# A graph layer on one core: x loaded in its natural order, the first adjacency tiles loaded from the start

## The chip, the cores and the metric

The kernel runs on one core of a Trainium2 chip. The core has five engines with a queue of instructions each: TensorE (PE), which multiplies matrices, VectorE (DVE), ScalarE (ACT), GpSimd (POOL) and SyncE (SP). They are ordered among each other by semaphores alone. Sixteen DMA engines move data between device memory and the on-chip memories. SP and ACT issue transfers on hardware queues, GpSimd on a software queue. The metric is the device time of one execution in microseconds (us).

## The reference

What is computed, cut to what matters. N is 8192 rows and D is 128 features; the adjacency matrix is 8192 x 8192 floats, 256 MB:

```python
sim = tanh(adj * adj)
filt = sim * (adj > 0)
vals, idx = top_k(filt, 350)              # a row keeps its 350 largest entries
new_adj = zeros.at[rows, idx].set(vals)
h2 = tanh(x @ W_proj + b_proj)
feat = relu(new_adj @ (h2 @ W_gcn) + b_gcn)
out = layernorm(x + feat)
```

## The kernel before

**The main part.** The output rows are taken in 16 groups of 512 (`GROUPS`), each group's adjacency columns in 8 chunks of 1024 (`CHUNKS`), so there are 128 chunks, numbered k. Two chunks are loaded together as a wide tile n of 4 MB by `load_wide` (line 606): 16 transfers of 256 KB, issued by POOL, into `a_tiles`, a ring of three slots. Wide tile 0 holds chunks 0 and 1, tile 1 chunks 2 and 3, and so on. A chunk then goes through these steps:

- DVE cuts the negative values (line 333) and ACT squares (line 390); for chunks 0 and 1, and for every eighth, DVE does both in one instruction (line 331);
- PE folds the squared chunk (line 521) for a count of its nonzero entries, which ACT takes for two chunks at a time (line 407);
- DVE turns the chunk by 32x32 blocks into `t_tiles`, a ring of four slots (`turn`, line 335);
- ACT takes the tanh of the turned chunk in place (`filter`, line 412);
- PE multiplies it by 1024 rows of g = tanh(x W_proj + b_proj) W_gcn, in 16 passes that add into a 128 x 512 accumulator (line 532).

At the end of a group come a relu, a turn back and the layer norm. The counts show at the end whether a row may have more than 350 nonzero entries; only then does a slow exact branch run, which takes no part here.

**The setup.** Before any product, g has to be there for all 8192 rows. It is made in 16 steps of 512 rows. In step s PE transposes 512 rows of x (line 488), ACT copies them out of PSUM (line 427); PE multiplies by W_proj two steps later (line 497, `PRE_BEHIND`), ACT takes the tanh into `h2_t` (line 435); PE multiplies by W_gcn four steps behind the transposes (line 505, `G_BEHIND`), and ACT copies g over the x that it was made from (line 439). Each engine goes through its instructions in the order in which they are written.

**What orders the start.** SP issues everything small: the unit matrix, x as 8 chunks of four transfers to 32 partitions each (line 252), the weights and the constants between them. POOL holds wide tiles 0 and 1 back until chunk 4 of x is in (line 611), and tile 2 until the last product of the setup (line 613), because the setup keeps its buffers `x_t` and `h2_t` in the third slot of `a_tiles`. On ACT the tanh of chunk 0 stands inside the setup, in step 12, and that of chunk 1 at its end (`head_steps`, line 421). DVE's first instruction waits for the constants (line 296).

Of the kernel before, what the change touches and what calls it, by code (L numbers as in the profile page):

```python
# [9 lines left out]
ACT = mybir.ActivationFunctionType  # L10
# [15 lines left out]
FOLD_ROWS = 4  # L26
FOLDS = 128 // FOLD_ROWS
ON_VECTOR = 8
PRE_BEHIND, G_BEHIND = 2, 4
HEAD = 2  # L30
LEAD = 2
STEP_BITS = 30
# [2 lines left out]
def build(nc, x, adj, w_proj, b_proj, w_gcn, b_gcn, eye, same_row, same_fold, fold, out):  # L35
# [15 lines left out]
    with ctx:  # L51
# [36 lines left out]
        over_i = sb("over_i", [1, 1], I32)  # L88


        x_all = g_sb
        x_t = a_tiles[:, A_RING - 1, 0:4, :]
        h2_t = a_tiles[:, A_RING - 1, 4:8, :]


        acc = ctx.enter_context(nc.psum_tensor("acc", [D, 2, GROUP], F32))
# [3 lines left out]
        eye_loaded = sem("eye_loaded")  # L100
        weights_loaded = sem("weights_loaded")
        consts_loaded = sem("consts_loaded")
        x_chunk_loaded = [sem(f"x_chunk_loaded{c}") for c in range(CHUNKS)]
        xt_ready = sem("xt_ready")
        xt_copied = sem("xt_copied")
        pre_ready = sem("pre_ready")
# [135 lines left out]

        @block.sync
        def _(sp):
            sp.dma_start(eye_sb[:, :], eye).then_inc(eye_loaded, 16)

            def load_x_chunk(c):

                w, u = divmod(c, 2)
                for q in range(4):  # L250
                    at = w * WIDE + q * RUN + u * QUARTER
                    sp.dma_start(x_all[32 * q:32 * q + 32, c, :, :],  # L252
                                 x[at:at + QUARTER, :].rearrange("(b r) d -> r b d", r=32))\
                        .then_inc(x_chunk_loaded[c], 16)

            for c in range(CHUNKS):
                load_x_chunk(c)
                if c == 1:
                    for dst, src in ((wp_sb[:, :], w_proj), (bp_sb[:, :], b_proj.rearrange("(d a) -> d a", a=1)),
                                     (wg_sb[:, :], w_gcn)):  # L260
                        sp.dma_start(dst, src).then_inc(weights_loaded, 16)
                if c == 3:
                    for dst, src in ((bg_sb[:, :], b_gcn.rearrange("(d a) -> d a", a=1)), (fold_sb[:, :], fold),
                                     (same_row_sb[:, :], same_row), (same_fold_sb[:, :], same_fold)):
                        sp.dma_start(dst, src).then_inc(consts_loaded, 16)

            for g in range(GROUPS):
                if g >= 1:
                    sp.wait_ge(y_ready, g + 2)
                sp.dma_start(x_sb[:, :].rearrange("p (t d) -> p t d", t=TILES), x_rows[GROUPS - 1 - g])\  # L270
                    .then_inc(x_loaded, 16)
                if g >= 1:
                    sp.wait_ge(o_ready, g)
                    sp.dma_start(out_rows[GROUPS - g], o_sb[:, :].rearrange("p (t d) -> p t d", t=TILES))\
                        .then_inc(o_stored, 16)
            sp.wait_ge(o_ready, GROUPS)
            sp.dma_start(out_rows[0], o_sb[:, :].rearrange("p (t d) -> p t d", t=TILES)).then_inc(o_stored, 16)

            sp.wait_ge(flag_ready, 1)
            over = sp.value_load(over_i[0:1, 0:1])  # L280
            with sp.If(over > 0):
                adj_tiles = adj.rearrange("(t p) n -> t p n", p=D)
                x_tiles = x.rearrange("(t p) d -> t p d", p=D)
                with sp.Fori(0, ROW_TILES) as t:
                    sp.wait_ge(e_out, t + 1)
                    sp.dma_start(e_a, adj_tiles[bass.ds(t, 1)].rearrange("a p n -> (a p) n")).then_inc(e_loaded, 16)
                    sp.dma_start(x_sb[:, 0:D], x_tiles[bass.ds(t, 1)].rearrange("a p n -> (a p) n"))\
                        .then_inc(e_loaded, 16)
                    sp.dma_start(x_sb[:, D:2 * D], b_gcn.rearrange("(a d) -> a d", a=1).broadcast_to([D, D]))\
                        .then_inc(e_loaded, 16)  # L290
# [3 lines left out]
        def _(dve):  # L294
# [40 lines left out]
            def turn(k):  # L335
                wait_squared(dve, k)
                dve.wait_ge(used, k + 1)
                V.transpose(t_tiles[:, k % T_RING, :].rearrange("p (b i r) -> p i b r", i=STRIPS, r=32),  # L338
                            a_chunk(k).rearrange("p i (b r) -> p i b r", r=32)).then_inc(turned, 1)

# [42 lines left out]
        @block.scalar  # L383
        def _(act):
            S = nc.scalar
            act.sem_inc(f_counted, 2)

            def square(k):
# [29 lines left out]


            g_flat = g_sb[:, :, :, :].rearrange("p c b d -> p (c b d)")  # L420
            head_steps = (X_STEPS - 4, X_STEPS + G_BEHIND - 1)
            for s in range(X_STEPS + G_BEHIND):
                if s < X_STEPS:
                    act.wait_ge(xt_ready, s + 1)
                    if s >= 4:
                        act.wait_ge(pre_ready, s - 3)
                    S.activation(x_t[:, s % 4, :], work[:, s % 3, :], ACT.Copy).then_inc(xt_copied, 1)  # L427
                m = s - PRE_BEHIND
                if 0 <= m < X_STEPS:
                    if m == 0:  # L430
                        act.wait_ge(weights_loaded, 48)
                    act.wait_ge(pre_ready, m + 1)
                    if m >= 4:
                        act.wait_ge(g_ready, m - 3)
                    S.activation(h2_t[:, m % 4, :], work[:, 3 + m % 3, :], ACT.Tanh, bias=bp_sb[:, :]).then_inc(h2_ready, 1)  # L435
                m = s - G_BEHIND
                if m >= 0:
                    act.wait_ge(g_ready, m + 1)
                    S.activation(g_flat[:, m * GROUP:(m + 1) * GROUP], acc[:, m % 2, :], ACT.Copy).then_inc(g_copied, 1)
                if s in head_steps:  # L440
                    filter(head_steps.index(s))
            act.wait_ge(consts_loaded, 64)

            for k in range(ALL):
# [30 lines left out]
        def _(pe):  # L475
# [3 lines left out]
            pe.wait_ge(eye_loaded, 16)  # L479
            for s in range(X_STEPS + G_BEHIND):  # L480
                if s < X_STEPS:
                    if s * TILES % BLOCKS == 0:
                        pe.wait_ge(x_chunk_loaded[s * TILES // BLOCKS], 64)
                    if s >= 3:
                        pe.wait_ge(xt_copied, s - 2)
                    for t in range(TILES):
                        c, b = divmod(s * TILES + t, BLOCKS)
                        ins = T.transpose(work[:, s % 3, t * D:(t + 1) * D], x_all[:, c, b, :], eye_sb[:, :])  # L488
                    ins.then_inc(xt_ready, 1)
                m = s - PRE_BEHIND  # L490
                if 0 <= m < X_STEPS:
                    if m == 0:
                        pe.wait_ge(weights_loaded, 48)
                    pe.wait_ge(xt_copied, m + 1)
                    if m >= 3:
                        pe.wait_ge(h2_ready, m - 2)
                    T.matmul(work[:, 3 + m % 3, :], wp_sb[:, :], x_t[:, m % 4, :], start=True, stop=True)\  # L497
                        .then_inc(pre_ready, 1)
                m = s - G_BEHIND
                if m >= 0:  # L500
                    pe.wait_ge(h2_ready, m + 1)
                    if m >= 2:
                        pe.wait_ge(g_copied, m - 1)
                    for n in range(TILES):
                        ins = T.matmul(acc[:, m % 2, n * D:(n + 1) * D], h2_t[:, m % 4, n * D:(n + 1) * D],  # L505
                                       wg_sb[:, :], start=True, stop=True)
                    ins.then_inc(g_ready, 1)
            pe.wait_ge(consts_loaded, 64)
            pe.wait_ge(g_copied, X_STEPS)
# [78 lines left out]
        def _(pool):  # L588
# [17 lines left out]
            def load_wide(n):  # L606

                g, w = divmod(n, WIDES)
                strips = adj[(GROUPS - 1 - g) * GROUP:(GROUPS - g) * GROUP, :].rearrange("(i c) n -> c i n", c=32)
                if n < A_RING - 1:  # L610
                    pool.wait_ge(x_chunk_loaded[CHUNKS // 2], 64)
                elif n == A_RING - 1:
                    pool.wait_ge(g_ready, X_STEPS)
                else:
                    done = 2 * (n - A_RING + 1)
                    if done <= LAST:
                        pool.wait_ge(folded, done)
                    else:
                        pool.wait_ge(a_counted, TILES * (done - LAST))
                    pool.wait_ge(turned, done)  # L620
                for j in range(4):
                    for q in (0, 2, 1, 3):
                        at = w * WIDE + q * RUN
                        pool.dma_start(a_tiles[32 * q + j:32 * q + 32:4, n % A_RING, :, :],  # L624
                                       strips[j::4, :, at:at + RUN]).then_inc(a_loaded[n % A_RING], 16)
# [49 lines left out]
```

## Time and profile before

| what | value |
|---|---|
| median of 3 runs | 1060.56 us (1060.09 to 1061.55) |
| the profiled execution | 1061.04 us, its span 1059.3 us |
| PE busy in the span | 96% |
| ACT busy | 90% |
| DVE busy | 88% |
| DMA, mean over the span | 267 GB/s |

The span runs from the first to the last instruction of the profiled execution; 1.7 us of its time lie outside. A busy share is an average over stages: here the setup (the first 63 us) and the main part differ, so rows of single stretches are read below. In rows of waits, what stands in brackets is how long the engine was idle just before and what ended that.

### The profile page before, as it was taken

What the parts mean: (1) busy time and instruction counts of PE and PEld (TensorE: products, weight loads), DVE (VectorE), ACT (ScalarE), POOL (GpSimd) and SP (SyncE); (2) the same over time, 40 slices, a digit from 0 to 9 for tenths busy, and PEclk for the clock granted to TensorE, in tenths of its full rate; (3) what the DMA queues carried; (4) which work ended last, traced back from release to release, by engine and by line L of the source; (5) the groups of instructions that cost most, each with busy time, mean ns of one, the idle gap of its engine ahead of it and who ended that gap; (6) DMA issues with size and microseconds to landing.
All of it is one profiled execution on the core that took longest, in us unless ns stands there. A gap on an engine that the chain in (4) does not pass through costs nothing.

```text
span 1059.3 us, 9131 instructions
## 1 busy us (share of the span) xinstructions
PE 1019.8 (96%) x3301; PEld 432.9 (41%) x3301; DVE 930.9 (88%) x458; ACT 954.8 (90%) x482; POOL 809.1 (76%) x1075
## 2 busy tenths in 40 slices
PE   7498999999999999999999999999999999999995
PEld 5353344444444344444444444444444444444432
DVE  0549989999998989999898999989899998989992
ACT  5488999999999898999989898998989899899993
POOL 3368789979887888888788888978788797879301
PEclk9799999999999999999999999999999999999998
DMA  9959898979888897988889798888979888888601
GB/s 210 290 191 320 296 307 265 315 258 316 297 280 278 275 315 237 309 294 266 280 281 315 236 309 287 275 276 278 313 242 309 281 283 276 275 304 269 228 1 32
DMA packets 174256, 282.58 MB, mean 267 GB/s; under 512 B 83456, under 2 KB 108672, under 8 KB 174208
## 3 DMA queue, kind: packets, MB, share of 16 engines
q0 software_dynamic: 147456, 269.03, 75.8%
q1 hardware_dynamic: 26752, 12.93, 4.9%
q8 instruction: 28, 0.46, 0.2%
q14 instruction: 20, 0.16, 0.0%
HBM read 277.17 MB, written 4.19 MB: 266 GB/s over the span
## 4 chain that ended last, share of the span: by engine, by line
PE 79%; DVE 9%; ACT 3%; issue 3%; DMA 2%; POOL 2%; SPq 1%; ACTq 0%; POOLq 0%; DVEq 0%
PE acc L532 72%; PE work L521 6%; DVE t_tiles L338 4%; DVE a_tiles L331 3%; DMA a_tiles<-in_adj 2%; ACT t_tiles L412 2%; POOL a_tiles L624 2%; ACT a_tiles L390 1%; SPq L252 1%; DVE a_tiles L333 1%; PE acc L540 1%; PE acc L505 1%; PE work L497 0%; DMA g_sb<-in_x 0%; ACT work L407 0%
## 5 line engine op out<-in xcount | busy, mean ns | idle before, releaser
L532 PE MATMUL acc<-t_tiles,g_sb 128*128 128x512 f32 x2048 | 911.3, 598 | 4.8 <-ACT t_tiles L412 4.8
L624 POOL DMA_DIRECT2D a_tiles<-in_adj x1024 | 744.3, 735 | 190.7 <-PE work L521 92.2
L338 DVE STREAM_TRANSPOSE t_tiles<-a_tiles 128x4096 f32<-128x4096 f32 x128 | 568.0, 4438 | 48.3 <-ACT a_tiles L390 48.1
L532 PEld LDWEIGHTS acc<-t_tiles,g_sb 128*128 128x128 f32 x2048 | 379.0, 190 | 490.9 <-issue 482.0
L412 ACT ACTIVATE t_tiles<-t_tiles 128x4096 f32<-128x4096 f32 x128 | 462.2, 3611 | 66.5 <-DVE t_tiles L338 66.1
L390 ACT ACTIVATE a_tiles<-a_tiles 128x4096 f32<-128x4096 f32 x105 | 378.9, 3609 | 2.9 <-DVE a_tiles L333 2.9
L333 DVE TENSOR_SCALAR a_tiles<-a_tiles 128x4096 f32<-128x4096 f32 x105 | 237.5, 2262 | 5.2 <-DMA a_tiles<-in_adj 5.2
L331 DVE SCALAR_TENSOR_TENSOR a_tiles<-a_tiles 128x4096 f32<-128x4096 f32 x23 | 100.8, 4381 | 24.0 <-DMA a_tiles<-in_adj 24.0
L521 PE MATMUL work<-a_tiles,fold_bf 128*32 128x512 bf16 x960 | 75.8, 392 | 2.7 <-ACT a_tiles L390 1.9
L600 POOL TENSOR_TENSOR o_sb<-y_sb,mean 128x512 f32<-128x512 f32 x15 | 32.9, 2193 | 39.1 <-DVE var_eps L325 38.8
L407 ACT ACTIVATE work<-work 128x1024 f32<-128x1024 f32 x60 | 60.5, 1008 | 0.0
L521 PEld LDWEIGHTS work<-a_tiles,fold_bf 128*32 128x32 bf16 x960 | 14.6, 94 | 84.2 <-issue 77.6
L400 ACT ACTIVATE junk<-a_tiles 128x1024 bf16<-128x1024 f32 x32 | 33.4, 1044 | 2.8 <-DVE a_tiles L331 2.7
L497 PE MATMUL work<-a_tiles,wp_sb 128*128 128x512 f32 x32 | 19.6, 697 | 14.2 <-ACT a_tiles L427 14.2
L305 DVE TENSOR_TENSOR y_sb<-acc,x_sb 128x512 f32<-128x512 f32 x16 | 10.9, 682 | 15.5 <-PE acc L540 15.5
L505 PEld LDWEIGHTS acc<-wg_sb,a_tiles 128*128 128x128 f32 x128 | 17.6, 201 | 7.8 <-issue 7.1
L488 PE MATMUL work<-eye_sb,g_sb 128*128 128x128 f32 x64 | 11.3, 311 | 6.6 <-DMA g_sb<-in_x 6.6
L505 PE MATMUL acc<-wg_sb,a_tiles 128*128 128x128 f32 x128 | 17.5, 284 | 0.0
L604 POOL TENSOR_TENSOR o_sb<-o_sb,rstd 128x512 f32<-128x512 f32 x15 | 15.6, 1041 | 1.2
L417 ACT ACTIVATE feat<-acc,bg_sb 128x512 f32<-128x512 f32 x16 | 10.8, 674 | 5.3 <-PE acc L532 5.3
L435 ACT ACTIVATE a_tiles<-work,bp_sb 128x512 f32<-128x512 f32 x16 | 11.1, 691 | 5.0 <-PE work L497 4.9
L602 POOL TENSOR_TENSOR rstd<-var_eps,minus_half 128x4 f32<-128x4 f32 x15 | 15.5, 1035 | 0.0
(36 smaller groups left out, 107.6 us busy)
## 6 DMA issues: line engine op xcount, KB each, us to landing
a_tiles<-in_adj POOLq DMA_DIRECT2D x1024, 256.0 KB, 4.7
g_sb<-in_x SPq DMA_DIRECT2D x32, 128.0 KB, 3.4
x_sb<-in_x SPq DMA_DIRECT2D x16, 256.0 KB, 2.8
out_dram<-o_sb SPq DMA_DIRECT2D x16, 256.0 KB, 2.7
eye_sb<-in_eye SPq DMA_DIRECT2D x1, 64.0 KB, 1.8
wp_sb<-in_L_gnn_W_proj SPq DMA_DIRECT2D x1, 64.0 KB, 3.2
wg_sb<-in_L_gnn_W_gcn SPq DMA_DIRECT2D x1, 64.0 KB, 3.3
same_row_sb<-in_same_row SPq DMA_DIRECT2D x1, 64.0 KB, 2.8
```

The costliest lines, as they stand in the source:

```text
L331: V.scalar_tensor_tensor(a, a, 0.0, a, ALU.max, ALU.mult).then_inc(squared_v, 1)
L333: V.tensor_scalar(a, a, 0.0, None, ALU.max).then_inc(cut_ready, 1)
L338: V.transpose(t_tiles[:, k % T_RING, :].rearrange("p (b i r) -> p i b r", i=STRIPS, r=32), a_chunk(k).rearrange("p i (b r) -> p i b r", r= ...
L390: S.activation(a_chunk(k), a_chunk(k), ACT.Square).then_inc(squared_s, 1)
L400: S.activation(junk[:, t % 2], a_chunk(k)[:, t * many:(t + 1) * many, :], ACT.Sign, accum_out=a_count[:, c, t:t + 1]).then_inc(a_counted, 1)
L407: S.activation(sums, sums, ACT.Sign, accum_out=f_count[:, k // 2:k // 2 + 1]).then_inc(f_counted, 1)
L412: S.activation(t, t, ACT.Tanh).then_inc(filtered, 1)
L505: ins = T.matmul(acc[:, m % 2, n * D:(n + 1) * D], h2_t[:, m % 4, n * D:(n + 1) * D], wg_sb[:, :], start=True, stop=True)
L521: ins = T.matmul(work[32 * w:32 * w + 32, k % 4, :], fold_bf[:, :], upper[:, 2 * s:2 * s + 2, low:low + QUARTER, 1], start=(s < 4), stop=( ...
L532: ins = T.matmul(acc[:, g % 2, :], g_sb[:, c, b, :], t_tiles[:, k % T_RING, b * GROUP:(b + 1) * GROUP], start=(c == 0 and b == 0), stop=(c ...
L600: G.tensor_tensor(o, y, mean[:, :].unsqueeze(2).broadcast_to([D, TILES, D]), ALU.subtract)\
L624: pool.dma_start(a_tiles[32 * q + j:32 * q + 32:4, n % A_RING, :, :], strips[j::4, :, at:at + RUN]).then_inc(a_loaded[n % A_RING], 16)
```

## The change

- x goes to all 128 partitions in its natural order (row 128 t + p on partition p): four transfers of 256 KB for the first quarter, then three of 1 MB. Each has a semaphore of its own.
- The unit matrix and the weights are issued by ACT; the constants by SP behind all of x. SP's first load for a layer norm waits for the setup's last projection.
- POOL waits for nothing before wide tiles 0, 1 and 2.
- `x_t` lies in four buffers that the layer norm uses later, `h2_t` in the fourth slot of `t_tiles`, written in the order in which the adjacency's columns lie. DVE's turn of chunk 3, the first into that slot, waits for the setup's last product.
- The product with W_gcn is 7 steps behind the transposes, and waits for the four tanh of its quarter.
- The tanh of chunks 0 and 1 stand behind the whole setup.

```diff
-PRE_BEHIND, G_BEHIND = 2, 4
+PRE_BEHIND, G_BEHIND = 2, 7
...
-        x_all = g_sb
-        x_t = a_tiles[:, A_RING - 1, 0:4, :]
-        h2_t = a_tiles[:, A_RING - 1, 4:8, :]
+        x_all = g_sb[:, :, :, :].rearrange("p (w u) b d -> p w (u b) d", u=2)
+        x_t = (feat, y_sb, o_sb, x_sb)
+        h2_t = t_tiles[:, T_RING - 1, :].rearrange("p (s m q r) -> p s m q r", s=2, q=4, r=32)
...
+            for q in range(4):
+                at = q * GROUP
+                sp.dma_start(x_all[:, 0, q * TILES:(q + 1) * TILES, :],
+                             x[at:at + GROUP, :].rearrange("(t p) d -> p t d", p=D)).then_inc(x_first_loaded[q], 16)
+            for w in range(1, WIDES):
+                sp.dma_start(x_all[:, w, :, :], x[w * WIDE:(w + 1) * WIDE, :].rearrange("(t p) d -> p t d", p=D))\
+                    .then_inc(x_wide_loaded[w - 1], 16)
+            for dst, src in ((bg_sb[:, :], b_gcn.rearrange("(d a) -> d a", a=1)), (fold_sb[:, :], fold),
+                             (same_row_sb[:, :], same_row), (same_fold_sb[:, :], same_fold)):
+                sp.dma_start(dst, src).then_inc(consts_loaded, 16)
+
+            sp.wait_ge(pre_ready, X_STEPS)
...
+                if k == T_RING - 1:
+                    dve.wait_ge(g_ready, X_STEPS)
                 V.transpose(t_tiles[:, k % T_RING, :].rearrange("p (b i r) -> p i b r", i=STRIPS, r=32),
...
-                if s in head_steps:
-                    filter(head_steps.index(s))
+            for k in range(HEAD):
+                filter(k)
...
                 m = s - G_BEHIND
                 if m >= 0:
-                    pe.wait_ge(h2_ready, m + 1)
+                    w, n = divmod(m, 4)
+                    pe.wait_ge(h2_ready, 4 * w + 4)
...
-                if n < A_RING - 1:
-                    pool.wait_ge(x_chunk_loaded[CHUNKS // 2], 64)
-                elif n == A_RING - 1:
-                    pool.wait_ge(g_ready, X_STEPS)
-                else:
+                if n >= A_RING:
```

On POOL's queue the first loads of the adjacency stood like this before (the names in brackets are the semaphores that an instruction waits for):

```order
L590 MEMSET minus_half 128x4
L624 DMA a_tiles<-in_adj 8x16x512 [waits x_chunk_loaded4,half_set]
L624 DMA a_tiles<-in_adj 8x16x512 x15
L624 DMA a_tiles<-in_adj 8x16x512 [waits x_chunk_loaded4]
L624 DMA a_tiles<-in_adj 8x16x512 x15
L624 DMA a_tiles<-in_adj 8x16x512 [waits g_ready]
```

With the change, 48 transfers follow the first small instruction of POOL:

```order
L591 MEMSET minus_half 128x4
L621 DMA a_tiles<-in_adj 8x16x512 [waits half_set]
L621 DMA a_tiles<-in_adj 8x16x512 x47
L621 DMA a_tiles<-in_adj 8x16x512 [waits turned,folded]
L621 DMA a_tiles<-in_adj 8x16x512 x15
```

The three wide tiles no longer wait for x or for the setup; the fourth waits for the main part, as before.

On ACT's queue the setup's 13th step and its end stood like this before (`a_tiles<-work` is the copy of transposed x, with `bp_sb` the tanh of h2, `g_sb<-acc` the copy of g, `t_tiles<-t_tiles` the tanh of an adjacency chunk):

```order
L439 ACTIVATE g_sb<-acc 128x512 [waits g_ready]
L412 ACTIVATE t_tiles<-t_tiles 128x4096 [waits turned]
L427 ACTIVATE a_tiles<-work 128x512 [waits pre_ready,xt_ready]
...
L435 ACTIVATE a_tiles<-work,bp_sb 128x512 [waits g_ready,pre_ready]
L439 ACTIVATE g_sb<-acc 128x512 [waits g_ready] x3
L412 ACTIVATE t_tiles<-t_tiles 128x4096 [waits turned]
L390 ACTIVATE a_tiles<-a_tiles 128x16x256 [waits cut_ready,consts_loaded]
```

The end of the setup on the same queue, with the change:

```order
L432 ACTIVATE t_tiles<-work,bp_sb 128x16x32 [waits g_ready,pre_ready]
L437 ACTIVATE g_sb<-acc 128x512 [waits g_ready] x6
L409 ACTIVATE t_tiles<-t_tiles 128x4096 [waits turned] x2
L387 ACTIVATE a_tiles<-a_tiles 128x16x256 [waits cut_ready,consts_loaded]
L387 ACTIVATE a_tiles<-a_tiles 128x16x256 [waits cut_ready]
```

The tanh of chunk 0 has left the middle of the setup, and both first tanh stand behind its last copy.

On PE's queue, with the change, the transposes of the setup's 13th step stand like this, between the products of the steps before:

```order
L497 MATMUL work<-y_sb,wp_sb 128x512 [waits h2_ready,xt_copied]
L507 MATMUL acc<-wg_sb,t_tiles 128x128 [waits g_copied,h2_ready]
L507 MATMUL acc<-wg_sb,t_tiles 128x128 x3
L488 MATMUL work<-eye_sb,g_sb 128x128 [waits xt_copied,x_wide_loaded3]
L488 MATMUL work<-eye_sb,g_sb 128x128 x3
L497 MATMUL work<-o_sb,wp_sb 128x512 [waits h2_ready,xt_copied]
```

They wait for the last quarter of x as a whole, and the products of earlier rows that stand behind them wait with them.

## Rows read from the trace of the kernel before

**Rows 1.** Page, part 1: busy time, share of the span, instructions.

```profile
PE 1019.8 (96%) x3301; PEld 432.9 (41%) x3301; DVE 930.9 (88%) x458; ACT 954.8 (90%) x482; POOL 809.1 (76%) x1075
```

**Rows 2.** Windows: length, busy us of PE, PEld, DVE, ACT, POOL; granted clock, DMA.

```profile
40.30:52.30 12.00, 0.00 (x0) 0.00 (x0) 11.97 (x3) 4.09 (x3) 0.00 (x0) 0.50 0.79 263
52.30:57.40 5.10, 5.04 (x12) 3.16 (x13) 5.10 (x3) 4.29 (x9) 0.00 (x0) 0.50 0.00 0
...
200.00:400.00 200.00, 200.00 (x641) 81.97 (x641) 186.37 (x90) 191.08 (x83) 168.46 (x219) 1.00 0.86 289
```

**Rows 3.** Timeline, setup and first product: start, us, engine, line, operation [idle before].

```profile
17.65 19.09 POOL L624 DMA_DIRECT2D a_tiles<-in_adj  x32 [16.79 <-DMA g_sb<-in_x]
...
30.98 0.60 PE L488 MATMUL work<-eye_sb,g_sb 128*128 128x128 f32 x4
...
33.17 0.60 PE L488 MATMUL work<-eye_sb,g_sb 128*128 128x128 f32 x4
...
39.27 4.43 DVE L331 SCALAR_TENSOR_TENSOR a_tiles<-a_tiles 128x4096 f32<-128x4096 f32 x1 [24.02 <-DMA a_tiles<-in_adj]
...
48.21 3.62 ACT L412 ACTIVATE t_tiles<-t_tiles 128x4096 f32<-128x4096 f32 x1 [14.24 <-DVE t_tiles L338]
...
52.36 2.07 PE L497 MATMUL work<-a_tiles,wp_sb 128*128 128x512 f32 x2 [14.22 <-ACT a_tiles L427]
...
57.52 1.05 PE L505 MATMUL acc<-wg_sb,a_tiles 128*128 128x128 f32 x8
...
59.27 2.96 PE L505 MATMUL acc<-wg_sb,a_tiles 128*128 128x128 f32 x24
...
62.27 0.60 ACT L439 ACTIVATE g_sb<-acc 128x512 f32<-128x512 f32 x1 [0.42 <-PE acc L505]
...
63.99 7.13 PE L532 MATMUL acc<-t_tiles,g_sb 128*128 128x512 f32 x16
```

**Rows 4.** DMA queues, 18 to 20 us: packets, MB, share of 16 engines.

```profile
q1 hardware_dynamic: 928, 0.45, 122.1%
```

**Rows 5.** DMA queues, 24 to 32 us.

```profile
q0 software_dynamic: 935, 1.83, 81.9%
q1 hardware_dynamic: 930, 0.46, 24.6%
```

**Rows 6.** DMA queues, 20 to 24 us.

```profile
q0 software_dynamic: 365, 0.58, 62.2%
q1 hardware_dynamic: 755, 0.36, 47.8%
```

**Rows 7.** DMA queues, 30 to 32 us.

```profile
q0 software_dynamic: 294, 0.55, 84.8%
q1 hardware_dynamic: 247, 0.12, 21.3%
```

**Rows 8.** DMA queues, 1.8 to 3.4 us.

```profile
q1 hardware_dynamic: 694, 0.33, 72.0%
```

**Rows 9.** DMA queues, 36 to 38 us.

```profile
q0 software_dynamic: 341, 0.70, 104.6%
```

**Rows 10.** Timeline of ACT in the main part, one stretch.

```profile
193.15 3.60 ACT L390 ACTIVATE a_tiles<-a_tiles 128x4096 f32<-128x4096 f32 x1
196.65 3.60 ACT L412 ACTIVATE t_tiles<-t_tiles 128x4096 f32<-128x4096 f32 x1
200.16 1.00 ACT L407 ACTIVATE work<-work 128x1024 f32<-128x1024 f32 x1
...
201.19 0.67 ACT L417 ACTIVATE feat<-acc,bg_sb 128x512 f32<-128x512 f32 x1
```

**Rows 11.** Timeline of PE: the product of chunk 10.

```profile
146.05 7.13 PE L532 MATMUL acc<-t_tiles,g_sb 128*128 128x512 f32 x16
```

**Rows 12.** Groups by line, DVE: count, busy us, mean ns, idle before.

```profile
L338 DVE STREAM_TRANSPOSE t_tiles<-a_tiles 128x4096 f32<-128x4096 f32 x128 | 568.0, 4438 | 48.3 <-ACT a_tiles L390 48.1
L333 DVE TENSOR_SCALAR a_tiles<-a_tiles 128x4096 f32<-128x4096 f32 x105 | 237.5, 2262 | 5.2 <-DMA a_tiles<-in_adj 5.2
```

More of the change, by code:

```diff
@@ L102, in build @@
         consts_loaded = sem("consts_loaded")
-        x_chunk_loaded = [sem(f"x_chunk_loaded{c}") for c in range(CHUNKS)]
+        x_first_loaded = [sem(f"x_first_loaded{q}") for q in range(4)]
+        x_wide_loaded = [sem(f"x_wide_loaded{w}") for w in range(1, WIDES)]
         xt_ready = sem("xt_ready")
@@ L244, in _ @@
         def _(sp):
[L245 to L265, printed above, removed]
+            for q in range(4):
[9 more added lines that the diff above has]
+            sp.wait_ge(pre_ready, X_STEPS)
             for g in range(GROUPS):
@@ L385, in _ @@
             S = nc.scalar
+            act.dma_start(eye_sb[:, :], eye).then_inc(eye_loaded, 16)
+            for dst, src in ((wp_sb[:, :], w_proj), (bp_sb[:, :], b_proj.rearrange("(d a) -> d a", a=1)),
+                             (wg_sb[:, :], w_gcn)):
+                act.dma_start(dst, src).then_inc(weights_loaded, 16)
             act.sem_inc(f_counted, 2)
@@ L420, in _ @@
             g_flat = g_sb[:, :, :, :].rearrange("p c b d -> p (c b d)")
-            head_steps = (X_STEPS - 4, X_STEPS + G_BEHIND - 1)
             for s in range(X_STEPS + G_BEHIND):
@@ L426, in _ @@
                         act.wait_ge(pre_ready, s - 3)
-                    S.activation(x_t[:, s % 4, :], work[:, s % 3, :], ACT.Copy).then_inc(xt_copied, 1)
+                    S.activation(x_t[s % 4][:, :], work[:, s % 3, :], ACT.Copy).then_inc(xt_copied, 1)
                 m = s - PRE_BEHIND
                 if 0 <= m < X_STEPS:
+                    w, q = divmod(m, 4)
                     if m == 0:
@@ L432, in _ @@
                     act.wait_ge(pre_ready, m + 1)
-                    if m >= 4:
-                        act.wait_ge(g_ready, m - 3)
-                    S.activation(h2_t[:, m % 4, :], work[:, 3 + m % 3, :], ACT.Tanh, bias=bp_sb[:, :]).then_inc(h2_ready, 1)
+                    if w >= 2:
+                        act.wait_ge(g_ready, 4 * (w - 1))
+                    S.activation(h2_t[:, w % 2, :, q, :], work[:, 3 + m % 3, :].rearrange("p (m r) -> p m r", r=32),
+                                 ACT.Tanh, bias=bp_sb[:, :]).then_inc(h2_ready, 1)
                 m = s - G_BEHIND
@@ L481, in _ @@
                 if s < X_STEPS:
-                    if s * TILES % BLOCKS == 0:
-                        pe.wait_ge(x_chunk_loaded[s * TILES // BLOCKS], 64)
+                    w, q = divmod(s, 4)
+                    if w == 0:
+                        pe.wait_ge(x_first_loaded[q], 16)
+                    elif q == 0:
+                        pe.wait_ge(x_wide_loaded[w - 1], 16)
                     if s >= 3:
@@ L486, in _ @@
                     for t in range(TILES):
-                        c, b = divmod(s * TILES + t, BLOCKS)
-                        ins = T.transpose(work[:, s % 3, t * D:(t + 1) * D], x_all[:, c, b, :], eye_sb[:, :])
+                        ins = T.transpose(work[:, s % 3, t * D:(t + 1) * D], x_all[:, w, q * TILES + t, :], eye_sb[:, :])
                     ins.then_inc(xt_ready, 1)
@@ L496, in _ @@
                         pe.wait_ge(h2_ready, m - 2)
-                    T.matmul(work[:, 3 + m % 3, :], wp_sb[:, :], x_t[:, m % 4, :], start=True, stop=True)\
+                    T.matmul(work[:, 3 + m % 3, :], wp_sb[:, :], x_t[m % 4][:, :], start=True, stop=True)\
                         .then_inc(pre_ready, 1)
@@ L500, in _ @@
                 if m >= 0:
-                    pe.wait_ge(h2_ready, m + 1)
+                    w, n = divmod(m, 4)
+                    pe.wait_ge(h2_ready, 4 * w + 4)
                     if m >= 2:
                         pe.wait_ge(g_copied, m - 1)
-                    for n in range(TILES):
-                        ins = T.matmul(acc[:, m % 2, n * D:(n + 1) * D], h2_t[:, m % 4, n * D:(n + 1) * D],
-                                       wg_sb[:, :], start=True, stop=True)
+                    for b in range(TILES):
+                        rows = h2_t[:, w % 2, n * TILES + b, :, :].rearrange("p q r -> p (q r)")
+                        ins = T.matmul(acc[:, m % 2, b * D:(b + 1) * D], rows, wg_sb[:, :], start=True, stop=True)
                     ins.then_inc(g_ready, 1)
```

## The prediction

> **What bounds the kernel now.** I read the page's busy shares first: PE is busy for 96% of the span, with ACT at 90% close behind [rows 1]. The windows by stage show where the missing 4% are. From 200 to 400 us PE is busy for all 200.00 us [rows 2], so in the main part whatever starts the products earlier or later moves the end by as much. The place to look is the setup, in the timeline [rows 3]. There PE goes through a step in 2.19 us (transposes at 30.98 and at 33.17), stops at about 38 us and goes on at 52.36, after 14.22 us that ended with ACT's copy of x: ACT stood in the first tanh of an adjacency chunk, which waited 14.24 us for DVE's turn of it, as DVE had waited 24.02 us for the first wide tile. That tile was issued from 17.65 us, behind x. The stop costs a second time: PE's granted clock is 0.50 (1.2 GHz) from 40.30 to 57.40 us, while PE does its first 5.04 us of work, against 1.00 (2.4 GHz) in the main part [rows 2]. The setup's last copy ends at 62.27 + 0.60 = 62.87 us, and the first product starts at 63.99 [rows 3].
>
> **What the end follows.** Call t the time at which the last copy of g ends. Behind t, ACT sets the pace: the kernel needs 11 tanh and 10 squares on ACT before the product of chunk 10, at 3.5 us from one to the next (193.15, 196.65, 200.16), with 5 counts of 1.03 (200.16 to 201.19) and a relu of 0.67 [rows 10]: 73.7 + 5.2 + 0.7 = 79.6 us (with 3.51 for each). DVE's turns (4.44) and cuts (2.26) [rows 12] make ACT wait twice in this order, about 1.1 us for the turn of chunk 2 and 2.0 for that of chunk 7, and a fold of some 0.6 stands ahead of the product: it starts at about t + 83.2 us in the changed kernel, where all 11 tanh lie behind t. Before, it started at 146.05 [rows 11], which is 62.87 + 83.2 as well: there one tanh was done ahead, but the third wide tile, issued only behind the setup, came late. So the gain or loss is t - 62.9 us, give or take 2, and everything hangs on when the setup ends.
>
> **The change part by part.** *The first tanh out of the setup.* The stop of 14.2 us and the half clock behind it (5.0 us of work at half speed, some 2.5 us) go. What is late next is x.
>
> *The adjacency not held back.* POOL's 48 issues start at about 0.9 us instead of 17.65. Then the software queue's first packets came after 20 us (between 18 and 20 only the hardware queue, q1, moved data [rows 4]), so about 2.4 us behind the issue: now at 3.3 us. The 32 issues from 17.65 took 19.09 us [rows 3], 0.6 for 256 KB, faster than the engines move it (0.70 MB in 2 us [rows 9]), so the software queue (q0) is never empty until its 12.58 MB (48 x 0.262) are through. x has 4.19 MB (8192 rows of 512 bytes), and had 0.33 by 3.4 us with nothing beside it [rows 8]; alone it moves 0.45 MB in 2 us, 225 GB/s [rows 4].
>
> *What x gets beside the adjacency* is the term that decides. The trace has one such stretch, 20 to 33 us, where the last x chunk and an x_sb load run beside the first two wide tiles. From 24 to 32 us the two queues moved 935 and 930 packets: one for one, though a packet of x has 512 bytes and q0 moved four times the bytes, 1.83 against 0.46 MB [rows 5]: 57 GB/s for x. From 20 to 24 us x had 755 packets against 365, 90 GB/s [rows 6], while the first adjacency transfers were only starting. From 30 to 32 us only the x_sb load is left, whose form (128 partitions, natural order) is that of the change: 0.12 against 0.55 MB, 60 and 275 GB/s [rows 7]. I take this last pair, and keep 57 and 90 GB/s as ends.
>
> The sum: the adjacency's 12.58 MB at 275 GB/s last 45.8 us, to 49.1 us. By then x has 0.33 + 45.8 x 0.060 = 3.08 MB; its third quarter (3.15 MB in all) lands at about 50, the last 1.04 MB at 225 GB/s by 54.7. PE does its 13th step only behind the ninth to twelfth, which wait for the third quarter as a whole. It has stood for several us by 50, so these four steps cost 4 x 2.19 + 2.5 for the half clock = 11.3 us, to 61.3; the last quarter is there. Then four full steps (8.8), two with a projection and a product (59.27 - 57.52 = 1.75 each), five with a product alone (2.96 / 3 = 0.99 each) [rows 3], and the last copy of 0.6: 17.8 us. t = 79.1, or 16.2 us later than before. On the profiled execution's own 1061.0 us (its median neighbours read 1060.6) that makes 1077 us.
>
> The ends: at 57 GB/s (and 229 for the adjacency) the third quarter lands at 52.3, t is 81.4, and the time 1080. At 90 GB/s to the end, the last quarter lands at 46.9 with PE just free for it, t is 64.7, and the time 1063.
>
> *What I cost at nothing, and under what cover.* The constants now lie behind x on SP's queue, and DVE's first instruction waits for them: DVE starts at about 55.4 instead of with the first tile. Its squares, turns and a cut up to the turn of chunk 1 (2 x 4.4, 2 x 4.44, 2.26) end at 75.3, before ACT wants that turn at t + 3.5 = 82.6; 7 us of cover, which is gone if x lands early and t shrinks. ACT issues four small transfers (at SP's pace, under 2 us) ahead of its first copy, which has to wait for x anyway. The h2 tanh writes runs of 32 elements: if each of the 16 took 0.1 us longer, PE's 2.19 us step would still hide it. DVE's new wait before the turn of chunk 3 ends at t, long before ACT lets it come to that. SP's wait for the last projection delays a load that the layer norm wants after 150 us. The product 3 steps further behind moves PE work from steps to the tail without adding any; it is in the 17.8.
>
> The trace puts the two queues at one packet for one, with transfers that bring an engine 16 packets and with an x_sb load that brings it 32 [rows 5, 7]. The Trainium skill, in "DMA: Bandwidth & Descriptors", section "Queues, rings and completion order", says that an engine changes rings only at packet boundaries, where a packet is a whole run of descriptors, typically 9 to 17 and at most 64. By that rule the larger x transfers would hold an engine for longer turns, and x would keep up (the first rival). The rows do not bear it out for these loads.
>
> **The rivals.** *First, the faster one: x gets long turns.* If an engine moved 32 x packets (256 KB over 16 engines, 1.17 us at 225 GB/s) for each adjacency transfer (256 KB, 0.75 us [rows 9]), x would run at 137 GB/s: second quarter at 16.2, then 12 steps without the first three products (26.3 - 2.7), the tail of 9.0 and 2.5 for the clock: t = 51.4, 11.5 us earlier, 1050 us. It decides from an x rate of about 92 GB/s on, above which t falls under 62.9. For it speaks the stretch from 20 to 24 us, against it the later ones [rows 5 to 7]. 12 in 100, with smaller gains up to 1058 another 4.
>
> *Second, no change:* the rate of the stretch from 20 to 24 us holds, 1063 or a little less. It needs an adjacency queue that does not fill, and its issues are too quick for that. 7 in 100 for within 0.2%.
>
> *Third, slower still:* a DVE held by the constants. If these share with the adjacency's rest and land some 10 us behind the sum above, the turn of chunk 1 ends near 85.5 and each later step of ACT starts 3 us late: 1080. It takes an adjacency that lasts to 65 us. 8 in 100, inside the range.
>
> **How the numbers follow.** The forecast, x starved, has 69 in 100, between 1063 and 1081; with the third rival 77 for slower by over 0.2% (2.1 us, about what a measurement of this kernel can tell). Faster has 16, the same 7. The likeliest case gives 1077. The range goes from 1054, leaving out the long turns' lower part (some 10 in 100), to 1083, which leaves out 6.
>
> **What would show it.** In the profile of the changed kernel: the two queues at about 60 and 275 GB/s from 4 to 49 us; PE waiting for x in g_sb three times, longest ahead of its ninth step, with a granted clock of 0.50 in these waits; no wait of 14 us for ACT; the setup's last copy at about 79 us and the product of chunk 10 at about 162. It is wrong if x has landed by 45 us, or if the setup ends before 63; the mechanism behind t is wrong if the product of chunk 10 is not 83 us behind its end.

## The result, and the profile after

The changed kernel takes 1052.17 us (median of 6 runs, 1049.44 to 1053.24), the kernel before 1060.14, run beside it: a ratio of 0.992, with a 95% interval of 0.9907 to 0.9933. It is 8 us faster; the forecast was 1077, and slower. The profiled execution of the changed kernel took 1053.01 us, with a span of 1051.2.

The page's first part, for [rows 1], in the same columns:

```profile
PE 1021.9 (97%) x3301; PEld 432.8 (41%) x3301; DVE 930.7 (89%) x458; ACT 954.4 (91%) x482; POOL 806.7 (77%) x1075
```

The work is the same, in a span 8.1 us shorter. The timeline shows where it was won (start, us, engine, line, operation, idle before), for [rows 3]; PE's rows are those of the waits for x and of the first product:

```profile
4.63 2.07 PE L488 MATMUL work<-eye_sb,g_sb 128*128 128x128 f32 x8 [4.63 <-DMA g_sb<-in_x]
...
10.25 1.12 PE L488 MATMUL work<-eye_sb,g_sb 128*128 128x128 f32 x4 [3.55 <-DMA g_sb<-in_x]
...
14.22 1.11 PE L488 MATMUL work<-eye_sb,g_sb 128*128 128x128 f32 x4 [1.15 <-DMA g_sb<-in_x]
...
20.42 1.11 PE L488 MATMUL work<-eye_sb,g_sb 128*128 128x128 f32 x4 [3.38 <-DMA g_sb<-in_x]
...
36.36 0.18 DVE L288 CAST fold_bf<-fold_sb 128x32 bf16<-128x32 f32 x1 [36.36 <-DMA same_fold_sb<-in_same_fold]
36.49 4.43 DVE L322 SCALAR_TENSOR_TENSOR a_tiles<-a_tiles 128x4096 f32<-128x4096 f32 x1
...
54.64 0.60 ACT L437 ACTIVATE g_sb<-acc 128x512 f32<-128x512 f32 x1 [0.30 <-PE acc L507]
55.13 7.11 ACT L409 ACTIVATE t_tiles<-t_tiles 128x4096 f32<-128x4096 f32 x2
...
58.80 1.91 PE L533 MATMUL acc<-t_tiles,g_sb 128*128 128x512 f32 x2 [2.37 <-ACT t_tiles L409]
```

PE's last wait for x ends at 20.42 us, ahead of the fifth step. By the semaphores' records the third quarter is in at 26.5 us and the last at 32.6; PE's ninth step, the first to want the third, starts at 28.72. The stop of 14.22 us is gone, and the setup's last copy ends at 55.24 us instead of 62.87. The product of chunk 10, for [rows 11]:

```profile
138.10 7.13 PE L533 MATMUL acc<-t_tiles,g_sb 128*128 128x512 f32 x16
```

It starts 82.9 us behind that copy; 83.2 was forecast. So the end followed the setup as the prediction said, and what failed is when the setup ends. The DMA queues from 14 to 30 us (packets, MB, share of 16 engines), for [rows 5] and [rows 7], show why:

```profile
q0 software_dynamic: 1516, 2.73, 56.2%
q1 hardware_dynamic: 1193, 2.38, 49.4%
```

x had 149 GB/s beside the adjacency's 171, not 60 beside 275. And a packet of x has 2.38 MB / 1193 = 2.0 KB: in the kernel before, and in every row that the prediction rested on, it had 0.5. The adjacency's packets are 1.8 KB on the mean; in the records these are 4 KB of data each, and somewhat more packets of 4 or 8 bytes.

### The profile page after: what moved, and what is told of

The parts are those of the page before. It is cut to its first block, busy times and chain, and to the rows that moved or that the text cites. A ratio compares the mean times of both kernels' runs of the same rounds, so it can differ in the third digit from the quotient of the medians.

```text
span 1051.2 us, 9102 instructions
## 1 busy us (share of the span) xinstructions
PE 1021.9 (97%) x3301; PEld 432.8 (41%) x3301; DVE 930.7 (89%) x458; ACT 954.4 (91%) x482; POOL 806.7 (77%) x1075
## 4 chain that ended last, share of the span: by engine, by line
PE 82%; DVE 7%; ACT 6%; issue 2%; DMA 2%; SPq 0%; POOL 0%; POOLq 0%
PE acc L533 73%; PE work L522 6%; DVE t_tiles L331 3%; ACT t_tiles L409 3%; DVE a_tiles L322 3%; ACT a_tiles L387 2%; DMA g_sb<-in_x 2%; PE acc L507 1%; PE work L497 1%; PE acc L541 1%; PE work L488 1%; ACT work L404 0%; DVE a_tiles L324 0%; SPq L248 0%; DVE stats L301 0%
## 5 line engine op out<-in xcount | busy, mean ns | idle before, releaser
L507 PEld LDWEIGHTS acc<-wg_sb,t_tiles 128*128 128x128 f32 x128 | 16.2, 191 | 5.4 <-issue 5.0
L432 ACT ACTIVATE t_tiles<-work,bp_sb 128x512 f32<-128x512 f32 x16 | 11.0, 689 | 8.1 <-PE work L497 5.5
L488 PEld LDWEIGHTS work<-eye_sb,g_sb 128*128 128x128 f32 x64 | 9.3, 171 | 19.0 <-DMA g_sb<-in_x 11.9
L507 PE MATMUL acc<-wg_sb,t_tiles 128*128 128x128 f32 x128 | 16.3, 276 | 0.0
```

The costliest lines, as they stand in the source:

```text
L507: ins = T.matmul(acc[:, m % 2, b * D:(b + 1) * D], rows, wg_sb[:, :], start=True, stop=True)
```

## The experiments

In the runs below, the time is the median of 4 runs (one run for the transfer of 2 MB). The kernel before, run beside them, took 1060.3 to 1060.6 us, and a ratio is to that.

### x in transfers of 256 KB

```diff
-                sp.dma_start(x_all[:, w, :, :], x[w * WIDE:(w + 1) * WIDE, :].rearrange("(t p) d -> p t d", p=D))\
-                    .then_inc(x_wide_loaded[w - 1], 16)
+                for j in range(4):
+                    at = w * WIDE + j * 4 * D
+                    sp.dma_start(x_all[:, w, j * 4:(j + 1) * 4, :],
+                                 x[at:at + 4 * D, :].rearrange("(t p) d -> p t d", p=D)).then_inc(x_wide_loaded[w - 1], 16)
...
-                        pe.wait_ge(x_wide_loaded[w - 1], 16)
+                        pe.wait_ge(x_wide_loaded[w - 1], 64)
```

> The changed kernel with the last three quarters of x in twelve transfers of 256 KB (4 rows per partition) instead of three of 1 MB (16 rows per partition). Theory A: the DMA engines serve the two queues one packet for one, and x kept up only because the 1 MB transfers went in packets of 2 KB (1536 packets for 3.1 MB) instead of 512 bytes. Then x falls to 57 to 73 GB/s beside the adjacency, the last quarter lands at 54 to 62 us instead of 32.6, the setup ends at 72 to 81 us instead of 55.2, and the time is 1070 to 1080 us. Theory B: x keeps up because of its 128 partitions and its natural order, whatever the size of a transfer: x lands by about 33 us, the time stays at 1052 us within 2.

Measured: 1072.46 us (1071.28 to 1074.59), a ratio of 1.0108 (1.0091 to 1.0125). The queues from 14 to 48 us, and from the timeline PE's waits for the three quarters and the setup's last copy:

```profile
q0 software_dynamic: 4904, 8.94, 81.4%
q1 hardware_dynamic: 4902, 2.43, 25.4%
```

```profile
26.84 1.11 PE L490 MATMUL work<-eye_sb,g_sb 128*128 128x128 f32 x4 [11.23 <-DMA g_sb<-in_x]
...
41.59 1.12 PE L490 MATMUL work<-eye_sb,g_sb 128*128 128x128 f32 x4 [6.27 <-DMA g_sb<-in_x]
...
56.12 1.11 PE L490 MATMUL work<-eye_sb,g_sb 128*128 128x128 f32 x4 [3.93 <-DMA g_sb<-in_x]
...
76.21 0.60 ACT L439 ACTIVATE g_sb<-acc 128x512 f32<-128x512 f32 x1 [0.30 <-PE acc L509]
```

4904 packets against 4902: one for one over 34 us. With 512 bytes in each, x has 71 GB/s, the setup ends at 76.81 us, and the kernel is as slow as the forecast's mechanism makes it. Cutting three transfers into twelve costs 20 us. Theory B has fallen.

### x in transfers of 512 KB

The same with two transfers of 8 rows per partition for each quarter.

```diff
+                for j in range(2):
+                    at = w * WIDE + j * 8 * D
+                    sp.dma_start(x_all[:, w, j * 8:(j + 1) * 8, :],
+                                 x[at:at + 8 * D, :].rearrange("(t p) d -> p t d", p=D)).then_inc(x_wide_loaded[w - 1], 16)
...
+                        pe.wait_ge(x_wide_loaded[w - 1], 32)
```

> The changed kernel with the last three quarters of x in six transfers of 512 KB (8 rows per partition). Theory A with packets that grow with the rows per partition (1 KB here): about 105 GB/s for x, third quarter at about 35 us, last at about 44, setup end at about 63, 1060 us within 4. Theory A with packets of 2 KB from 16 rows on only, else 512 bytes: as with 256 KB, 1070 to 1080 us. Theory B: 1052 us within 2.

Measured: 1073.36 us (1071.55 to 1074.09), a ratio of 1.0115 (1.0099 to 1.0132). The queues from 16 to 48 us:

```profile
q0 software_dynamic: 4603, 8.39, 81.0%
q1 hardware_dynamic: 4606, 2.32, 25.8%
```

Packets of 0.5 KB again, one for one. The packet does not grow little by little with the transfer.

### Each quarter in two transfers of 64 partitions

```diff
+                rows = x[w * WIDE:(w + 1) * WIDE, :].rearrange("(t p) d -> p t d", p=D)
+                for low in (0, 64):
+                    sp.dma_start(x_all[low:low + 64, w, :, :], rows[low:low + 64]).then_inc(x_wide_loaded[w - 1], 16)
...
+                        pe.wait_ge(x_wide_loaded[w - 1], 32)
```

> The changed kernel with each of the last three quarters of x in two transfers of 512 KB, each to 64 partitions with all 16 rows per partition. It tells apart what makes the packet larger. If it is the rows per partition (16): packets of 2 KB again, x at about 150 GB/s beside the adjacency, 1052 us within 2. If it is the size of the transfer (1 MB): packets of 512 bytes, x at 72 GB/s, 1071 to 1075 us.

Measured: 1079.1 us (1078.64 to 1082.91), a ratio of 1.0187 (1.0166 to 1.0208), slower than the 1071 to 1075 expected. The queues from 16 to 32 us:

```profile
q0 software_dynamic: 2009, 3.68, 82.6%
q1 hardware_dynamic: 2007, 1.01, 24.6%
```

With all 16 rows per partition the packet has 0.5 KB, so the rows per partition do not make it larger by themselves; the two halves, each of 512 KB, have the packets of the 512 KB transfers. Both queues are also slower than with those (63 GB/s for x against 72, 230 for the adjacency against 262), and the setup ends 5 us later (81.07 us against 76.12). Why 64 partitions at a time are slower was not tried.

### The second half of x in one transfer of 2 MB

```diff
...
+            sp.dma_start(x_all[:, 2:4, :, :].rearrange("p w t d -> p (w t) d"),
+                         x[2 * WIDE:4 * WIDE, :].rearrange("(t p) d -> p t d", p=D)).then_inc(x_wide_loaded[1], 16)
...
+                    elif q == 0 and w < 3:
```

> The changed kernel with the second half of x in one transfer of 2 MB (32 rows per partition); PE waits for all of it ahead of its ninth step. If packets grow on with the rows per partition: 4 KB each, x at about half of 320 GB/s or a little more. If 2 KB is a ceiling, 150 GB/s as in the changed kernel, the half lands at about 33 us, PE's ninth step waits for it some 5 us longer than in the changed kernel, and the time is 1055 to 1060 us.

Measured: 1059.5 us in one run. The queues from 16 to 30 us, and PE's wait ahead of the ninth step:

```profile
q0 software_dynamic: 1225, 2.34, 54.8%
q1 hardware_dynamic: 1049, 2.11, 50.5%
```

```profile
32.89 1.11 PE L489 MATMUL work<-eye_sb,g_sb 128*128 128x128 f32 x4 [4.62 <-DMA g_sb<-in_x]
```

x has 151 GB/s, and 2.11 MB in 1049 packets are 2.0 KB each; the records show none of 4 KB on this queue. Two KB hold for 1 and for 2 MB.

### The first adjacency load held back

```diff
+                if n == 0:
+                    pool.wait_ge(x_wide_loaded[1], 16)
                 if n >= A_RING:
```

> The changed kernel with the first adjacency load held back until the third quarter of x is in (one wait more on POOL, nothing else). Theory A: x alone lands at 225 GB/s or more, its third quarter at about 14 to 16 us, PE goes through the setup without waits and ends it at 46 to 48 us; the first wide tile lands at about 31 us all the same, since it no longer shares the engines (350 GB/s alone), so DVE ends the turn of chunk 1 at about 50.5 and hides behind the setup: 1043 to 1046 us. Rival: the early adjacency is what gained the 8 us; held back, the first tile comes late again and the gain shrinks, 1052 us or more.

Measured: 1046.69 us (1046.43 to 1047.97), a ratio of 0.9872 (0.9855 to 0.9888): faster than the change by some 5 us. The timeline of ACT and DVE:

```profile
32.40 4.42 DVE L322 SCALAR_TENSOR_TENSOR a_tiles<-a_tiles 128x4096 f32<-128x4096 f32 x1 [13.12 <-DMA a_tiles<-in_adj]
...
43.11 0.60 ACT L437 ACTIVATE g_sb<-acc 128x512 f32<-128x512 f32 x1 [0.30 <-PE acc L507]
43.61 3.61 ACT L409 ACTIVATE t_tiles<-t_tiles 128x4096 f32<-128x4096 f32 x1
...
52.20 3.62 ACT L409 ACTIVATE t_tiles<-t_tiles 128x4096 f32<-128x4096 f32 x1 [4.98 <-DVE t_tiles L331]
```

The setup ends at 43.71 us, 11.5 earlier than in the change. The first tile is there for DVE at 32.4, and in the change DVE could start at 36.49: there the tile had landed at about 31 us, but the constants, behind x on the same queue, came last. Now the second tanh waits for DVE, 4.98 us, and sets the pace: the bound has moved from x to the first tile. The time lies 0.7 us above the range expected: the setup ended earlier than expected, but the turn of chunk 1 ended at about 52.2 us instead of 50.5, and so did not hide behind it.

### Transfers of 256 KB, held back

The edits of the first experiment and of the hold together (the hold counts to 64).

> x in 256 KB transfers (512-byte packets, the slow form of the first experiment, 1072.5 us) and the first adjacency load held back until the third quarter of x is in. Theory A: packet size matters only while both queues are full; held back, x lands alone, third quarter at about 16 us, last at about 27; PE does not wait: 1046 to 1049 us, as with the 1 MB transfers held. Rival: 256 KB transfers are slow by themselves, 1055 us or more.

Measured: 1046.95 us (1046.21 to 1048.05), a ratio of 0.9874 (0.9858 to 0.9891). The queue of x from 8 to 14 us, first with 1 MB transfers held, then with 256 KB:

```profile
q1 hardware_dynamic: 881, 1.74, 105.5%
```

```profile
q1 hardware_dynamic: 3507, 1.74, 120.4%
```

Alone, both move 1.74 MB in 6 us, 290 GB/s, in 881 or in 3507 packets: there the size of a packet cost or gave nothing. It decides 20 us only where another queue is full (1072.46 and 1052.17 us without the hold, 1046.95 and 1046.69 with it).

### The tanh alone, on the kernel before

```diff
-            head_steps = (X_STEPS - 4, X_STEPS + G_BEHIND - 1)
...
-                if s in head_steps:
-                    filter(head_steps.index(s))
+            for k in range(HEAD):
+                filter(k)
```

> The kernel before with one part of the change: the tanh of chunks 0 and 1 behind the whole setup, all loads and buffers as before. Theory A: PE no longer stops for 14.2 us, the setup ends at about 46 to 47 us instead of 62.9; the first wide tile still lands at 39.2, so DVE ends the turn of chunk 1 at about 59, which is where ACT's second tanh starts; the products run as if the setup had ended at 55.5, and the time is 1052 to 1055 us, the whole gain of the change. Rival: the parts are worth something only together (the third tile still waits for the setup's end, the first still for x): the time stays at 1058 to 1062 us.

Measured: 1053.42 us (1053.33 to 1053.60), a ratio of 0.9933 (0.9916 to 0.9949): nearly the whole gain of the change, by moving two calls. Its timeline of ACT:

```profile
44.90 0.60 ACT L438 ACTIVATE g_sb<-acc 128x512 f32<-128x512 f32 x1 [0.42 <-PE acc L504]
48.06 3.62 ACT L412 ACTIVATE t_tiles<-t_tiles 128x4096 f32<-128x4096 f32 x1 [2.56 <-DVE t_tiles L338]
58.92 3.62 ACT L412 ACTIVATE t_tiles<-t_tiles 128x4096 f32<-128x4096 f32 x1 [7.24 <-DVE t_tiles L338]
```

The setup ends at 45.50; the second tanh waits for DVE, which had the first tile at 39.2 as before. In the change it starts at about 58.6 (the second of the pair from 55.13): two ways to the same place.

### The tanh back in the middle of the changed kernel

```diff
+            head_steps = (X_STEPS - 4, X_STEPS + G_BEHIND - 1)
...
+                if s in head_steps:
+                    filter(head_steps.index(s))
...
-            for k in range(HEAD):
-                filter(k)
```

> The changed kernel with one part undone: the tanh of chunk 0 is back in the setup's 13th step, that of chunk 1 at its end. Theory A: ACT comes to it at about 40.5 us and waits for DVE's turn, which ends at 45.4; the setup's last copy moves from 55.2 to about 66, one tanh is then done ahead, and the product of chunk 10 comes at 146 instead of 138 us: 1059 to 1061 us, the whole gain of the change gone. Rival: the early adjacency has made the middle place harmless, 1052 to 1055 us.

Measured: 1056.64 us (1054.66 to 1057.34), a ratio of 0.9957 (0.994 to 0.9973), between the two expectations. The timeline of ACT and PE:

```profile
46.23 3.62 ACT L409 ACTIVATE t_tiles<-t_tiles 128x4096 f32<-128x4096 f32 x1 [4.62 <-DVE t_tiles L331]
...
50.39 2.07 PE L498 MATMUL work<-y_sb,wp_sb 128*128 128x512 f32 x2 [4.59 <-ACT y_sb L424]
...
62.24 0.60 ACT L438 ACTIVATE g_sb<-acc 128x512 f32<-128x512 f32 x1 [0.30 <-PE acc L508]
...
142.21 7.13 PE L534 MATMUL acc<-t_tiles,g_sb 128*128 128x512 f32 x16
```

PE stops for 4.59 us, and the setup ends at 62.84 us, not at the expected 66, and within 0.1 of the kernel before. Yet the product of chunk 10 (the last row) starts at 142.21, not at 146.05 [rows 11]: DVE's wait of 5.2 us for the third tile's first chunk [rows 12] is gone. So with the tanh in the middle, the third tile's early load is worth some 4 us; this is read from the two traces, no run changes that load alone. With the tanh moved alone, the setup ends early enough for the third tile to be issued from 45.16 us, and it holds up nothing there either: that one move brings nearly all of the 8 us.

### The first quarter of x in one transfer too

```diff
-            for q in range(4):
-                at = q * GROUP
-                sp.dma_start(x_all[:, 0, q * TILES:(q + 1) * TILES, :],
-                             x[at:at + GROUP, :].rearrange("(t p) d -> p t d", p=D)).then_inc(x_first_loaded[q], 16)
+            sp.dma_start(x_all[:, 0, :, :], x[0:WIDE, :].rearrange("(t p) d -> p t d", p=D)).then_inc(x_first_loaded[0], 16)
...
```

> The changed kernel with the first quarter of x in one transfer of 1 MB too, adjacency from the start as in the changed kernel. Theory A: x now goes in 2 KB packets from its first byte, so the first quarter is complete at about 8 us instead of 14.2, the second at about 15 instead of 20.4; PE starts 3 us later but no longer waits for pieces, the setup ends at about 50 instead of 55.2: 1046 to 1048 us. Rival: the later first step costs what the faster rest gains, 1051 us or more.

Measured: 1047.27 us (1047.05 to 1047.83), a ratio of 0.9875 (0.9858 to 0.9891). Four small transfers meant for an early start were the slow ones, as PE's waits at 10.25 and 14.22 us in the change show. Now PE has the whole first quarter at 8.13 us, and the setup ends at 49.19, from the timeline of PE and ACT:

```profile
8.13 2.79 PE L487 MATMUL work<-eye_sb,g_sb 128*128 128x128 f32 x12 [8.13 <-DMA g_sb<-in_x]
...
48.59 0.60 ACT L434 ACTIVATE g_sb<-acc 128x512 f32<-128x512 f32 x1 [0.30 <-PE acc L506]
49.08 3.61 ACT L406 ACTIVATE t_tiles<-t_tiles 128x4096 f32<-128x4096 f32 x1
52.98 3.62 ACT L406 ACTIVATE t_tiles<-t_tiles 128x4096 f32<-128x4096 f32 x1 [0.28 <-DVE t_tiles L328]
```

The adjacency's first packet also came later than in the change, at 6.46 us against 4.15, though POOL's first issue stands at 1.42 in both; how much of the gain is this, the run does not tell apart. The queues from 10 to 26 us:

```profile
q1 hardware_dynamic: 1311, 2.62, 54.7%
q0 software_dynamic: 1307, 2.45, 51.0%
```

With packets of 2 KB, too, the two queues move one packet for one.

### A hold that ends earlier, and the turn of chunk 1 ahead of a cut

```diff
+                if n == 0:
+                    pool.wait_ge(x_wide_loaded[0], 16)
                 if n >= A_RING:
...
-                if k < HEAD - 1:
+                if k < HEAD:
                     turn(k)
-                elif k >= HEAD:
+                elif k > HEAD:
                     turn(k - 1)
```

> The changed kernel with the first adjacency load held back until the second quarter of x is in (at about 11 us), and DVE's turn of chunk 1 ahead of the cut of chunk 2. Theory A: with adjacency held, the products follow DVE's turn of chunk 1, which is 20 us behind the first wide tile. The tile lands at about 30 us (32.4 with the hold at the third quarter), the turn comes 2.3 us earlier in DVE's order: ACT's second tanh starts at about 48 instead of 52.2, and the time is 1042 to 1044 us. Rival: x beside the adjacency is late again for PE and the setup ends later than 43.7; then it is 1046 us or more.

Measured: 1044.4 us (1044.34 to 1044.54), a ratio of 0.9847 (0.9831 to 0.9864): the fastest version, 16 us under the kernel before and 8 under the change. POOL, DVE and ACT in its timeline:

```profile
11.98 28.50 POOL L623 DMA_DIRECT2D a_tiles<-in_adj  x48 [11.12 <-DMA g_sb<-in_x]
...
32.22 4.43 DVE L322 SCALAR_TENSOR_TENSOR a_tiles<-a_tiles 128x4096 f32<-128x4096 f32 x1 [8.69 <-DMA a_tiles<-in_adj]
...
45.46 4.45 DVE L331 STREAM_TRANSPOSE t_tiles<-a_tiles 128x4096 f32<-128x4096 f32 x1
...
49.94 3.62 ACT L409 ACTIVATE t_tiles<-t_tiles 128x4096 f32<-128x4096 f32 x1 [2.50 <-DVE t_tiles L331]
```

The second tanh starts 2.3 us earlier than with the first hold, of which 2.1 are the cut that the turn no longer waits for. The other half failed: POOL's first issue came 3.3 us sooner (11.98 us; 15.29 with the first hold), but the first tile only 0.2 us (32.22 against 32.40). From 12 to 16 us x's queue alone moved data (1.16 MB); the adjacency's first packet came at 16.83 us, 4.9 us behind the issue, with the first hold at 17.68, 2.4 behind it. Why it came so late, no run shows. What the traces do show is that the later of x and the first tile is complete at about the same time in all three: 32.6 us in the change (x), 32.4 and 32.2 with the holds (the tile). Both have to go through the same engines.

## Why the prediction was wrong

**The step that failed** is the term "what x gets beside the adjacency": "I take this last pair", 60 and 275 GB/s, because the x_sb load's "form (128 partitions, natural order) is that of the change". By size it was the form of the first four transfers alone. Nor was that load alone from 30 to 32 us [rows 7]: the last transfer of x landed at 31.1. The three of 1 MB went in packets of 2 KB, and x had 149 GB/s from 14 to 30 us. The third quarter, forecast for about 50 us as what PE waits for longest, was in at 26.5, and neither it nor the last held PE up; the waits ended with the second quarter, at 20.42. The rate of x alone was also too low: 225 GB/s in the sum, 290 in the held runs. One end of the range is added up slightly wrong: at 90 GB/s the last quarter lands at about 46.3 us by the prediction's own numbers, not 46.9, which moves that end by under 1 us.

**What was right in that step** is the count: where both queues are full, they move one packet for one. The 512-byte forms show it nearly to the packet (4904 to 4902), the kernel with all of x in 2 KB packets too (1307 to 1311). In the change itself it was 1516 to 1193 from 14 to 30 us: from 16 to 18 x moved only 63 packets against 302, and from 18 on 971 against 1022; why x's queue lagged in those 2 us stays open. With the 512-byte forms the kernel takes 1072.46 to 1073.36 us: 12 to 13 us slower than before, where the prediction had 16 for its rate of 60 GB/s (measured 71 to 72). The first rival, that larger transfers hold an engine for longer turns, is what happened, with turns of 2 KB instead of the 16 KB that it supposed. That its 137 GB/s and 1050 us lie near the measured 149 and 1052 is in part luck: it had both queues' turns eight to nine times too large, and their ratio about right. Its chance, 12 in 100 and 4 more, was far too small: rows of 16 and of 32 packets per engine had been taken to speak for transfers that bring an engine 128 rows.

The Trainium skill, in "DMA: Bandwidth & Descriptors", section "Queues, rings and completion order", lets an engine change rings at packet boundaries only, and this case's traces agree in that: the larger packet takes the larger share. The 9 to 17 descriptors that it calls typical fit no form of x here: the records hold 512 bytes or 2 KB, one row of x or four.

**The gain or loss as t - 62.9 us** held: the setup ends 7.6 us earlier, the time fell by 8.0. With the first hold t alone no longer gives the time: t is 11.5 us earlier than in the change, the time falls by some 5. Counted from the start of the second tanh, the product of chunk 10 comes 79.4 to 79.6 us later in every run where the third tile is in time (for the last hold 129.41 - 49.94, with the tanh back 142.21 - 62.74), against 83.3 in the kernel before (146.05 - 62.76), where the third tile came late. That this lateness and the tanh done ahead would cancel was right.

**The covers.** The constants behind x were named as a cover of 7 us. In the change DVE waits for them until 36.36 us, and the turn of chunk 1 still ends before the second tanh. With the setup ending earlier, as in the held versions, DVE's chain is what sets the pace, so the cover was used up as the text said it would be with an early x, by the first tile and not by the constants. The half clock was foreseen in the waits. The windows' granted clock does not show it there (1.00 from 4 to 23 us; the trace's first record of the clock starts at 24.9), but PE's times do: four transposes took 1.11 us at 20.42 and 0.60 at 25.23. Not foreseen was the drop ahead of the first product, which followed 2.37 us of idle PE; this window has the columns of [rows 2]:

```profile
59.00:62.40 3.40, 3.40 (x5) 1.32 (x5) 0.00 (x0) 3.40 (x2) 3.40 (x7) 0.50 0.76 216
```

ACT sets the pace there, and the product of chunk 10 came no later for it: 79.5 us behind the second tanh, as in the other runs.

**What each part was worth.** Moving the tanh gains 7 us on the kernel before (1053.42). Not holding the adjacency back, which stands in the change beside it, costs some 5 us in the changed kernel (1046.69 with a hold): it takes from x what PE waits for, and brings the first tile no earlier to DVE. One transfer for the first quarter wins back the same without a hold (1047.27), and there too the second tanh then waits for DVE. Buffers out of the third slot go with a gain of some 4 us if the tanh stays (1056.64), since the third tile can load during the setup; this was not tried by itself. The larger transfers are worth 20 us without a hold and nothing with it.

**What stays open** is why a transfer of 1 MB goes in packets of 2 KB and one of 512 KB does not. The runs exclude the rows per partition by themselves, and show no growth from 1 to 2 MB. Open as well is what delays the adjacency's first packet, 2.4 to 5.0 us behind POOL's first issue.

## What to carry to other kernels

Here two full DMA queues moved one packet for one (4904 to 4902), so the one with small packets starved, whatever it was needed for: read packets and MB of each queue in a stretch where both are full, and take a rate from a row only for a transfer of the same size, since x cut in four lost half its rate (149 to 71 GB/s). Hold the bulk load back until what the engines need first is in: here, with x in packets of 2 KB, the later of x and the first tile was complete at 32 to 33 us with a hold or without. And where an engine goes through its instructions in order, look first for the one that waits for something far behind: moving two calls gave nearly all that the whole change gave.

## What was not expected of the hardware

- A transfer of x of 1 or 2 MB went in packets of 2 KB, of 128, 256 and 512 KB in packets of 512 bytes; each row of x is 512 bytes in device memory in all of them.
- Alone, both sizes moved 290 GB/s (1.74 MB in 6 us, in 881 or 3507 packets); beside the adjacency's full queue (packets of 1.8 KB on the mean) 149 and 71.
- Transfers to 64 partitions at a time lowered both queues' rates, x from 72 to 63 and the adjacency from 262 to 230 GB/s.
- The adjacency's queue moved its first packet 2.4 to 5.0 us behind POOL's first issue, the latter in the run where x went in 2 KB packets from the start.
